# Four-layer graph network: the second dense product of the sum layers without transposes

### What does this kernel compute?

```python
for l in range(3):
    agg = segment_sum(h[src], dst, num_segments=n)
    z = h + agg
    z = z @ W1[l] + b1[l]
    z = (z - bn_mean[l]) * rsqrt(bn_var[l] + BN_EPS) * gamma[l] + beta[l]
    z = relu(z)
    h = relu(z @ W2[l] + b2[l])
```

### What does the change do?

The second product takes the activations as the stationary operand, block by block, and the weights as the moving one. Its result has nodes on partitions, so the transposes fall away. The bias `b2` is now one row broadcast to all partitions (an additional load), which VectorE adds. ScalarE makes the first part with a ReLU, VectorE the remainder, ScalarE the second part, VectorE the next remainder, ScalarE the third part. In the last layer ScalarE writes the ReLU straight to `hN`. `rest` is the same memory as `z`, so VectorE waits for the last part before it copies the next sums. The split of the input of the first layer stays as it was.

```diff
+                b2_rows = scores[:, 0:L * D].rearrange("p (l d) -> p l d", l=L)
...
+                        sp.dma_start(b2_rows, T["L3_gnn_b2"].unsqueeze(0).broadcast_to([P, L, D])).then_inc(S["in"], 16)
...
-                        pe.wait_ge(S["in"], 16 * 8)
+                        pe.wait_ge(S["in"], 16 * 9)
...
                         def second_product(l, n):
                             pe.wait_ge(S["m1_act"], n + 1)
-                            for h in range(2):
-                                ins = nc.tensor.matmul(pM[:, h * 512:h * 512 + HW], w[:, l, 1, :], t1[:, h * HW:(h + 1) * HW], start=True, stop=True)
-                            ins.then_inc(S["m2"], 1)
-
-                        def turn_back(n):
-                            pe.wait_ge(S["h_new"], n + 1)
-                            pe.wait_ge(S["tr_used"], n + 1)
+                            pe.wait_ge(S["sum"], n + 1)
                             for k in range(GB):
-                                ins = nc.tensor.transpose(pT[:, k * P:(k + 1) * P], t1[:, k * P:(k + 1) * P], ident[:, :])
-                            ins.then_inc(S["tr"], 1)
+                                ins = nc.tensor.matmul(pT[:, k * P:(k + 1) * P], t1[:, k * P:(k + 1) * P], w[:, l, 1, :], start=True, stop=True)
+                            ins.then_inc(S["rows"], 1)
...
                                 if before is not None and b == 6:
                                     second_product(before, n - 1)
-                                if before is not None and b == 10:
-                                    turn_back(n - 1)
...
-                                act.wait_ge(S["m2"], n + 1)
-                                nc.scalar.activation(t1[:, :].rearrange("p (h n) -> p h n", h=2), halves(pM), ACT.Relu,
-                                                     bias=cols[:, B2][:, l:l + 1]).then_inc(S["h_new"], 1)
+                                act.wait_ge(S["sum"], n + 2)
+                                if l == L - 1:
+                                    nc.scalar.activation(hN[:, c * GB:(c + 1) * GB, :], rest, ACT.Relu).then_inc(S["h_out"], 1)
+                                    continue
+                                o = group(l + 1, c)
+                                nc.scalar.activation(o[:, :, 0, :], rest, ACT.Relu).then_inc(S["part"], 1)
+                                act.wait_ge(S["left"], 2 * n + 1)
+                                nc.scalar.activation(o[:, :, 1, :], rest, ACT.Copy).then_inc(S["part"], 1)
+                                act.wait_ge(S["left"], 2 * n + 2)
+                                nc.scalar.activation(o[:, :, 2, :], rest, ACT.Copy).then_inc(S["h_next"], 1)
...
                                 dve.wait_ge(S["agg"], n + 1)
+                                if l == L - 1 and c:
+                                    dve.wait_ge(S["h_out"], c)
+                                elif n:
+                                    dve.wait_ge(S["h_next"], n)
                                 nc.vector.tensor_copy(z[:, :].rearrange("p (h n) -> p h n", h=2), halves(pZ[n % 2])).then_inc(S["z_ready"], 1)
-                                dve.wait_ge(S["tr"], n + 1)
-                                turned = pT[:, 0:CHUNK].rearrange("p (b d) -> p b d", b=GB)
-                                if l < L - 1:
-                                    split(l + 1, c, turned)
-                                    dve.wait_ge(S["h_split"], n + NG + 1)
-                                    dve.sem_inc(S["tr_used"], 1)
-                                else:
-                                    nc.vector.tensor_copy(hN[:, c * GB:(c + 1) * GB, :], turned).then_inc(S["tr_used"], 1)
+                                dve.wait_ge(S["rows"], n + 1)
+                                nc.vector.tensor_tensor(rest, pT[:, 0:CHUNK].rearrange("p (b d) -> p b d", b=GB),
+                                                        b2_rows[:, l, :].unsqueeze(1).broadcast_to([P, GB, D]), ALU.add).then_inc(S["sum"], 1)
+                                if l == L - 1:
+                                    continue
+                                o = group(l + 1, c)
+                                dve.wait_ge(S["part"], 2 * n + 1)
+                                nc.vector.scalar_tensor_tensor(rest, rest, 0.0, o[:, :, 0, :], ALU.max, ALU.subtract).then_inc(S["left"], 1)
+                                dve.wait_ge(S["part"], 2 * n + 2)
+                                nc.vector.tensor_tensor(rest, rest, o[:, :, 1, :], ALU.subtract).then_inc(S["left"], 1)
```

More of the change, by code:

```diff
@@ L1948, in gin @@
                 pT = pb(s, "i_pT", [P, 1024])
-                names = ("in", "cols_t", "cols_c", "sd", "sd_d", "tr", "tr_used", "h_split", "agg", "z_ready", "m1", "m1_act", "m2", "h_new", "bn")
+                names = ("in", "cols_t", "cols_c", "sd", "sd_d", "rows", "h_split", "sum", "part", "left", "h_next", "h_out", "agg", "z_ready", "m1", "m1_act", "bn")
                 S = {n: sem(f"i_{n}") for n in names}
@@ L1999, in aggregate @@
                                 if isinstance(c, int) and b % GB == 0:
-                                    pe.wait_ge(S["h_split"], l * NG + b // GB + 1)
+                                    if l:
+                                        pe.wait_ge(S["h_next"], (l - 1) * NG + b // GB + 1)
+                                    else:
+                                        pe.wait_ge(S["h_split"], b // GB + 1)
                                 for t in range(3):
@@ L2022, in _ @@
                         second_product(L - 1, n)
-                        turn_back(n)
                     @block.scalar
@@ L2034, in _ @@
                                 if n:
-                                    act.wait_ge(S["tr"], n)
+                                    act.wait_ge(S["rows"], n)
                                 nc.scalar.activation(t1[:, :].rearrange("p (h n) -> p h n", h=2), halves(pM), ACT.Relu, bias=cols[:, BETA][:, l:l + 1],
                                                      scale=cols[:, GAMMA][:, l:l + 1]).then_inc(S["m1_act"], 1)
-                                act.wait_ge(S["m2"], n + 1)
-                                nc.scalar.activation(t1[:, :].rearrange("p (h n) -> p h n", h=2), halves(pM), ACT.Relu,
-                                                     bias=cols[:, B2][:, l:l + 1]).then_inc(S["h_new"], 1)
+                                act.wait_ge(S["sum"], n + 2)
[8 more added lines that the diff above has]
+                                nc.scalar.activation(o[:, :, 2, :], rest, ACT.Copy).then_inc(S["h_next"], 1)
                     @block.vector
@@ L2053, in _ @@
                         dve.sem_inc(S["z_ready"], 2)
-                        dve.sem_inc(S["tr_used"], 1)
+                        dve.sem_inc(S["sum"], 1)
                         split(0, 0, hN[:, 0:GB, :])
@@ L2074, in _ @@
                                 dve.wait_ge(S["agg"], n + 1)
+                                if l == L - 1 and c:
+                                    dve.wait_ge(S["h_out"], c)
+                                elif n:
+                                    dve.wait_ge(S["h_next"], n)
                                 nc.vector.tensor_copy(z[:, :].rearrange("p (h n) -> p h n", h=2), halves(pZ[n % 2])).then_inc(S["z_ready"], 1)
-                                dve.wait_ge(S["tr"], n + 1)
-                                turned = pT[:, 0:CHUNK].rearrange("p (b d) -> p b d", b=GB)
-                                if l < L - 1:
-                                    split(l + 1, c, turned)
-                                    dve.wait_ge(S["h_split"], n + NG + 1)
-                                    dve.sem_inc(S["tr_used"], 1)
-                                else:
-                                    nc.vector.tensor_copy(hN[:, c * GB:(c + 1) * GB, :], turned).then_inc(S["tr_used"], 1)
-                        dve.wait_ge(S["tr_used"], L * NG + 1)
+                                dve.wait_ge(S["rows"], n + 1)
[8 more added lines that the diff above has]
+                                nc.vector.tensor_tensor(rest, rest, o[:, :, 1, :], ALU.subtract).then_inc(S["left"], 1)
         alpha_sum = sb(ctx, "alpha_sum", [P, NB], fp32)
```

### What does the profiler show before the change?

One profiled execution on the slowest core, in us unless ns is written; L12 is line 12 of the kernel. 1 busy time (PEld: TensorE's weight loads), 2 busy tenths in 40 slices (PEclk: granted clock), 3 DMA queues, 4 the chain that ended last, 5 costly groups with the idle time before them and its releaser, 6 DMA issues. The chain is left out here.

```text
span 1948.2 us, 32569 instructions
## 1 busy us (share of the span) xinstructions
PE 1589.2 (82%) x11347; PEld 1270.7 (65%) x11347; DVE 1145.1 (59%) x2649; ACT 498.4 (26%) x1157; POOL 473.7 (24%) x443
## 2 busy tenths in 40 slices
PE   0449999999999950599969988992599479999994
PEld 0237777777777750499969988992366257777773
DVE  6758888888888854177757766886422362222101
ACT  0114444444444410310020002002566300000000
POOL 9037777777777600000000000000000000000000
PEclk9969999999999965599989998996799789999997
DMA  8334444444444403000000000002000200000002
GB/s 52 81 89 112 121 116 119 115 119 115 115 116 115 99 1 103 4 1 1 1 5 2 1 3 3 1 2 70 1 0 0 69 9 1 0 1 0 1 1 66
DMA packets 114682, 89.11 MB, mean 46 GB/s; under 512 B 50991, under 2 KB 103117, under 8 KB 114525
## 3 DMA queue, kind: packets, MB, share of 16 engines
q1 hardware_dynamic: 101181, 59.55, 13.1%
q0 software_dynamic: 13344, 27.57, 6.4%
HBM read 75.60 MB, written 11.46 MB: 45 GB/s over the span
## 5 line engine op out<-in xcount | busy, mean ns | idle before, releaser
L448 POOL DMA_INDIRECT e_q<-q_table,src_i x417 | 423.7, 1016 | 145.2 <-issue 133.5
L1387 DVE SCALAR_TENSOR_TENSOR g_acc<-g_acc,g_al,counts 128x640 f32<-128x640 f32 x375 | 325.0, 883 | 100.3 <-PE g_ps L1463 89.1
L1463 PE MATMUL g_ps<-g_val,g_acc 128*128 128x129 f32 x2500 | 288.1, 279 | 4.0 <-ACT g_val L1338 1.9
L1463 PEld LDWEIGHTS g_ps<-g_val,g_acc 128*128 128x128 f32 x2500 | 286.2, 195 | 4.7 <-ACT g_val L1338 4.3
L2003 PE MATMUL i_pZ<-counts,i_first 128*128 (+1 forms) x1500 | 210.8, 302 | 0.3 <-DVE i_cols L2057 0.3
L2003 PEld LDWEIGHTS i_pZ<-counts,i_first 128*128 128x128 bf16 x1500 | 147.6, 98 | 61.2 <-issue 3.1
L587 DVE TENSOR_SCALAR e_koh<-e_iota,e_key 128x800 bf16<-128x800 f16 x417 | 176.8, 452 | 3.5 <-PE e_pC L763 3.5
L602 DVE CUSTOM_DVE_ANT_0 e_z<-e_z,e_a,e_lin 128x128 f32<-128x128 f32 x417 | 125.1, 349 | 78.8 <-ACT e_z L500 78.4
L763 PE MATMUL e_pC<-e_koh,e_loh 128*128 128x448 bf16 x834 | 166.0, 336 | 4.1 <-DVE e_koh L587 4.1
L1463 PE MATMUL g_ps<-hN,g_acc 128*128 128x129 f32 x1250 | 144.0, 278 | 2.1 <-DVE g_acc L1387 1.9
L1463 PEld LDWEIGHTS g_ps<-hN,g_acc 128*128 128x128 f32 x1250 | 142.6, 194 | 2.5 <-ACT hN L1338 2.1
(11 more groups left out here) (315 smaller groups left out, 1790.1 us busy)
## 6 DMA issues: line engine op xcount, KB each, us to landing
e_e<-in_edge_attr SPq DMA_DIRECT2D x138, 192.0 KB
e_q<-q_table,src_i POOLq DMA_INDIRECT x417
e_drow<-in_dst SPq DMA_DIRECT2D x138, 48.0 KB
x_dram<-r_x SPq DMA_DIRECT2D x3, 1600.0 KB
e_kwin<-k_table SPq DMA_DIRECT2D x139, 16.1 KB
out_x<-r_x SPq DMA_DIRECT2D x1, 1536.0 KB
q_table<-t_x SPq DMA_DIRECT2D x3, 322.5 KB, 4.0
k_table<-t_x SPq DMA_DIRECT2D x3, 322.5 KB, 5.2
```

What stands on the lines that cost most here:

```text
L448: nc.gpsimd.indirect_dma_start(out=q_rows[:, g % RING, k, :], out_offset=None, in_=table, in_offset=bass.IndirectOffsetOnAxis(ap=ids[:, g, ...
L1387: nc.vector.scalar_tensor_tensor(ring[:, n % SLOT, :], r[:, c % 2, :], C[:, b:b + 1], counts[:, b, c * CHUNK:(c + 1) * CHUNK], ALU.max, AL ...
L1463: ins = nc.tensor.matmul(pO[c % 2][:, at(k, WD):at(k, WD) + WD], ring[:, n % SLOT, k * P:(k + 1) * P], val[:, b, :], start=(b == 0 and k i ...
```

### How fast was the old version?

| what | value |
|---|---|
| median of 3 runs (lowest, highest) | 1948.43 us (1948.27, 1953.69) |
| profiled execution: own time, span | 1950.03 us, 1948.2 us |
| TensorE busy share of the span, mean granted clock | 82%, 0.912 |
| adjacency matmuls in the sum layers, first to last start | 1572.0 to 1917.5 us |
| last parameter load of the stage issued; first transpose that waits for it | 1568.54 us; 1571.41 us |
| VectorE copy `z` from `pZ`: busy, idle before it waiting for TensorE | 12.4 us, 118.5 us over 15 |
| ScalarE ReLU behind first product: busy, idle before it | 13.2 us, 259.0 us over 15 |
| ScalarE ReLU behind second product: busy, idle before it | 11.9 us, 50.6 us over 15 |
| VectorE copy of five blocks, and each of the five split steps | 0.82 us each |

### Did it help?

The edit hardly moved the run time (-0.43%).

The changed kernel takes 1942.68 us (median of 8 runs, 1941.4 to 1944.41); the kernel before took 1949.87 us beside it (8 runs, 1948.23 to 1955.49). The ratio is 0.9957, 95% interval 0.9944 to 0.9970: 0.43% faster. The profiled execution took 1942.91 us, its span is 1940.8 us, 7.4 us under that of before.

The account below looks back on a forecast made before the run. TensorE was taken to set the pace in the graph sum layers, so only its stream, the head and the tail count. -7.1 - 1.2 + 0.6 = -7.7 us gave 1940.7 us, between 1938.0 and 1943.5.

Parts of the forecast that it names:

- The main cause: Graph sum layers: removing five transposes frees TensorE 0.55 us per group; a group changes by -0.51 us, fourteen by -7.1 us.
- the tail: Last group, where nothing hides the chain: transposes to copy cost 1.37 us; 1.2 us taken off.
- the head: Start of the stage: waits for one more load, issued 0.3 to 0.5 us later; +0.6 us as an estimate.
- The price of the product in its new form: Second product per group: ten f32 records hold TensorE 1.12 us, loads hidden, against 1.08 us for the old four.
- The way to a slower kernel: Second product: ten weight loads do not hide, product 2.0 us, group +0.4 us, near 1953 us; slower given 0.03.
- The chain between VectorE and ScalarE: bf16 parts pass six times between the engines, each about 0.85 us and a handover, 6 to 7 us, staying hidden.

### Why was the prediction right?

It forecast 1940.7 us, within 1938.0 to 1943.5 us; 1942.68 us were measured. The main cause stood as forecast, and the terms at the two ends were too small. They err in opposite directions (1.33 us more gained in the tail, 0.73 us more lost in the head), and two stretches that the forecast did not have (-0.72 and +1.56 us) nearly make up for the rest: that the forecast change of -7.7 us and the -7.4 us between the two profiles lie 0.3 us apart is in part luck.

**The main cause: the transposes leave a stream that TensorE bounds.** In the three sum layers TensorE runs without a pause, so only what holds it counts. This stretch of the kernel before shows it busy for 345.80 of 346 us (columns: stretch, its length, busy time of PE, PEld, DVE, ACT and POOL, granted clock, DMA share, GB/s):

```profile
1572.00:1918.00 346.00, 345.80 (x2432) 248.72 (x2432) 73.43 (x95) 23.68 (x29) 0.00 (x0) 0.99 0.00 1
```

Five f32 transposes held it for 0.55 us per group, and without them and with the 0.04 us dearer product a group took 22.56 instead of 23.07 us. With unread transposes, for which nobody waits, put back into the changed kernel, the period of a group rose from 22.56 to 23.11 us and the time to 1950.69 us, ratio 1.0001 to the kernel before. With the product in its new form but all parts made by VectorE, the kernel took 1942.54 us, ratio 0.9957, like the whole change. With the parts made by ScalarE and VectorE in turns, but the old product and its transposes, fourteen periods took 322.96 us, as before. So the product in its new form brings all of the gain in the stream, and the turns bring nothing.

**The price of the product in its new form was read rightly.** The prediction took 1.12 us for the ten records from a product of ten 130-column records in the attention layers, against 1.08 us for the old form. The trace shows 1.12 us, and fourteen periods fell by 7.11 us against the forecast 7.1 us. The Trainium skill, "TensorE: Matmul & The Clock Gate", section "What a matmul computes", says that the stationary operand enters transposed; that is why exchanging the operands gives rows of nodes, and the trace agrees: VectorE's addition of the bias row follows the ten records directly, with no transpose between them. The Trainium skill, "FP8 and Floating Point Precision", section "TensorE Precision Notes", counts four passes for a true f32 product; 640 columns times four at 2.4 GHz are 1.07 us, an estimate from that page's count at the full clock, for both forms; the trace's 1.08 and 1.12 us lie within 5% of it.

**The way to a slower kernel did not occur.** It was that the weight loads of freshly written data would not hide, so that a product takes 2.0 us. The ten loads ran from 1671.12 to 1672.34 beside the ten records that started at 1671.25, and the product held the engine for 1.12 us.

**The chain between VectorE and ScalarE stayed hidden, and was shorter than forecast.** The prediction allowed 6 to 7 us, six operations of about 0.85 us and their handovers. From the addition to the last part it took 4.85 us (1672.57 to 1677.42): ScalarE's three operations took 0.74 us each, a handover 0.02 to 0.04 us, and 9.8 us were left before the shared buffer was wanted.

**The tail was mis-sized: 2.53 us were gained, not 1.2 us.** The prediction counted only the way from the transposes to the copy, 1.37 us there, and took off 1.2 us. A further 0.88 us lies in the second product itself. In the last group TensorE has no adjacency matmuls beside it, and in the kernel before the granted clock fell while that product ran, as these stretches of it show (columns as above):

```profile
1917.80:1921.00 3.20, 1.34 (x4) 0.68 (x4) 0.83 (x1) 0.88 (x1) 0.00 (x0) 1.00 0.00 0
1921.00:1923.30 2.30, 2.25 (x4) 0.97 (x4) 0.00 (x0) 0.00 (x0) 0.00 (x0) 0.57 0.00 0
```

The same stretches of the changed kernel:

```profile
1912.90:1916.10 3.20, 1.35 (x5) 0.68 (x5) 0.82 (x1) 0.88 (x1) 0.00 (x0) 1.00 0.00 0
1916.10:1917.50 1.40, 1.38 (x10) 1.18 (x10) 0.00 (x0) 0.00 (x0) 0.00 (x0) 1.00 0.00 0
```

The old form ran mostly at half the clock, 1.2 GHz (mean 0.57) and took 2.25 us, the new form at the full 2.4 GHz and took 1.38 us. The old form took 2.46 us in the run with the old product and turns; the new form took 1.38 us in all four profiles that have it. The form itself is not shown to be the reason. The product starts 3.20 us after the last copy of sums in both forms, TensorE was busy for 1.34 and 1.35 us in between, and the clock of the old form fell 0.1 to 0.3 us later in its two profiles. In the four profiles of the new form it fell 5.5 to 7.8 us after that copy, when the product was over. Why stays open, so these 0.88 us are not shown to belong to the change. The last 0.28 us lie outside the products and the transposes: most of it between the last write of `hN` and the first load of the next stage, 1.05 us before (VectorE's copy ends at 1926.36) and 0.83 us now (ScalarE's ReLU ends at 1919.11).

**The head was mis-sized: it grew by 1.33 us, not 0.6 us.** The prediction put the issue of the last load 0.3 to 0.5 us later and counted 0.6 us. It was issued 0.53 us later against the stage's start (2.86 us after the first load instead of 2.33), but it also took longer from issue to first use, 3.67 us instead of 2.87 us. That second part is what the forecast left out; the added load moves 192 KB, as much as the weights before it, but whether its size is the reason was not measured apart. With TensorE waiting for the eight old loads alone, the head was 5.12 us against 6.53 us.

**What stands beside the sum.** The first group was shorter by 0.72 us, and the span up to this stage, with the same instructions, longer by 1.56 us. Neither is shown to belong to the change. The first load of this stage came between 1565.58 and 1568.81 us over six profiles, and the two that have the old product lie 2.6 us apart. The first group starts at half clock in every profile; from its first matmul to the copy of its sums it took 22.1 to 23.5 us over the six, by how soon the full clock came.

### What carries over to other kernels?

Where a dense product is followed by transposes on the engine that bounds the stage, try exchanging its operands: the stationary one decides which dimension lands on partitions, and here the product cost 1.12 instead of 1.08 us while 0.55 us of transposes fell away. Moving work between two engines that both waited for a third changed nothing here, so measure the two halves of such a change apart. A load that is needed late should have a semaphore of its own, or the first wait of the stage pays for it (here 1.3 us beside a gain of 7.1 us in the stream).

### What did the runs show that was not expected?

An f32 transpose holds TensorE for half of what an f32 product of the same columns takes: 0.55 us against 1.12 us for five blocks of 128 columns at full clock, in five records against ten. The length of the first group of the stage goes with the granted clock, as the second three microseconds of its stream show. The run with parts by VectorE alone, first group 23.49 us from its first matmul to the copy of its sums:

```profile
1577.12:1580.12 3.00, 3.00 (x14) 1.70 (x13) 2.86 (x5) 0.00 (x0) 0.00 (x0) 0.53 0.00 0
```

The run with unread transposes, first group 22.09 us:

```profile
1576.95:1579.95 3.00, 3.00 (x24) 2.16 (x23) 2.86 (x5) 0.00 (x0) 0.00 (x0) 1.00 0.00 0
```

The same instructions, 1.4 us apart, with 14 matmuls in one stretch and 24 in the other: a difference of that size between two single profiles says nothing of a change. A handover between VectorE and ScalarE cost 0.02 to 0.04 us (1672.57 + 0.82 to 1673.43 is 0.04; 1673.43 + 0.74 to 1674.19 is 0.02), much less than had been allowed for it.
